# Eight-core Perceiver block: the last pair of heads is divided before it is turned and mixed, and the channel attention's queue is thinned

**Profile.** The page is one execution under the profiler, slowest core; times in us unless marked ns, Lnnn a source line. Parts: engine busy times, 40 slices in busy tenths (PEclk is TensorE's granted clock), DMA queues, the critical chain, the costliest instruction groups (busy, mean ns, idle before and its releaser), DMA issues.

```text
span 241.3 us, 4043 instructions; the slowest of 8 cores (237.4 to 241.3 us)
## 1 busy us (share of the span) xinstructions
PE 217.5 (90%) x1648; PEld 158.0 (66%) x1648; DVE 143.9 (60%) x322; ACT 93.3 (39%) x203; POOL 7.1 (3%) x14
## 2 busy tenths in 40 slices
PE   8668699798897999999989899888999989999994
PEld 8325685567895898898845575667843344877462
DVE  1316926656599999999967977764151135237300
ACT  3011143158848777875631643204112113012320
POOL 1000000131000000000000000000000010000000
PEclk9999979999999999999999999997999999999999
DMA  6999999899999999090438999999999999930000
GB/s 159 302 328 324 332 344 315 279 304 301 250 341 330 341 353 338 39 340 11 174 91 242 301 225 297 382 348 331 329 336 262 385 321 287 281 157 0 0 3 22
DMA packets 8462, 60.96 MB, mean 253 GB/s; under 512 B 1764, under 2 KB 2532, under 8 KB 5500
## 3 DMA queue, kind: packets, MB, share of 16 engines
q1 hardware_dynamic: 8364, 60.64, 77.7%
q10 hardware_dynamic: 80, 0.07, 0.1%
HBM read 60.57 MB, written 0.13 MB: 252 GB/s over the span
## 4 chain that ended last, share of the span: by engine, by line
PE 73%; DVE 9%; DMA 9%; ACT 3%; SPq 3%; issue 2%; DVEq 0%; ACTq 0%
PE ps L250 63%; DMA wkr<-in_wkr 9%; PE ps L369 4%; DVE fw L470 1%; DVE fw_q L471 1%; PE ps L980 1%; DVE aE L1391 1%; DVE a_st L1386 1%; DVE s_st L1293 1%; PE ps L299 1%; ACT ET L434 1%; PE ps L723 1%; PE ps L760 1%; ACT Ex L1119 1%; PE ps L905 1%
## 5 line engine op out<-in xcount | busy, mean ns | idle before, releaser
L250 PE MATMUL ps<-kv,ET 128*128 128x128 f32 x208 | 26.9, 275 | 0.0
L250 PEld LDWEIGHTS ps<-kv,ET 128*128 128x128 f32 x208 | 25.3, 192 | 0.0
L434 ACT COPY ET<-ps 128x512 f32<-128x512 f32 (+2 forms) x32 | 16.8, 536 | 14.2 <-PE ps L369 12.3
L471 DVE TENSOR_TENSOR fw_q<-fw,fr_m 128x1024 bf16<-128x1024 f32 x17 | 20.8, 1225 | 0.6
L470 DVE TENSOR_TENSOR fw<-fw,fr_m 128x1024 f32<-128x1024 f32 x17 | 20.8, 1225 | 0.6
L1119 ACT ACTIVATE Ex<-ps,s_st 128x804 f32<-128x804 f32 (+2 forms) x24 | 16.7, 708 | 6.7 <-DVE s_st L1296 6.6
L460 ACT ACTIVATE fr_m<-fw 128x1024 bf16<-128x1024 f32 x18 | 19.2, 1064 | 0.0
L369 PE MATMUL ps<-head,Ex 128*128 128x128 f32 x104 | 16.5, 276 | 2.2 <-ACT ET L434 1.6
L1293 DVE TENSOR_REDUCE s_st<-ps 128x1 f32<-128x804 f32 (+2 forms) x24 | 15.7, 703 | 3.0 <-PE ps L250 2.9
L250 PE MATMUL ps<-head 128*128 128x128 f32 x114 | 17.0, 301 | 0.0
L250 PEld LDWEIGHTS ps<-head 128*128 128x128 f32 x114 | 15.4, 211 | 1.9 <-issue 1.7
(11 more groups left out here) (235 smaller groups left out, 388.4 us busy)
## 6 DMA issues: line engine op xcount, KB each, us to landing
wq<-in_wq SPq DMA_DIRECT2D x4, 1024.0 KB, 16.5
wo<-in_wo SPq DMA_DIRECT2D x2, 2048.0 KB, 24.3
gwv<-in_gwv SPq DMA_DIRECT2D x2, 2048.0 KB, 19.7
gwk<-in_gwk SPq DMA_DIRECT2D x2, 2048.0 KB, 14.8
gwo<-in_gwo SPq DMA_DIRECT2D x2, 2048.0 KB, 25.3
kcq<-in_kcq SPq DMA_DIRECT2D x2, 1536.0 KB, 19.3
fw<-in_fgate SPq DMA_DIRECT2D x1, 3072.0 KB, 13.7
fw<-in_fup SPq DMA_DIRECT2D x1, 3072.0 KB, 22.0
```

The lines of the kernel that those rows point to most:

```text
L250: return pe.matmul(o, lhsT, rhs, start=first, stop=last, skip_group_check=True)
L434: act.copy(ET[:, 4 * k:4 * k + w, :].rearrange("p j r -> p (j r)"), ps[:, 4 + n % 2, 0:w * P]).then_inc(S["et_ready"], 1)
L471: dve.tensor_tensor(fw_q[:, d // NFD, d % NFD, :], pair_of(fw, d), mark, ALU.subtract).then_inc(S["fr_whole"], 1)
```

**Timings so far.**

| what | value |
|---|---|
| time, median of 3 runs (lowest to highest) | 251.66 us (242.7 to 252.59) |
| the profiled execution's own time / span of its slowest core | 243.09 us / 241.3 us |
| spans of the eight cores | 237.4 to 241.3 us |
| busy, share of span: TensorE (PE), VectorE (DVE), ScalarE (ACT) | 90%, 60%, 39% |
| chain that ended last, by engine | PE 73%, DVE 9%, DMA 9%, ACT 3% |
| ACT copies ET<-ps of 128x512 (32 of them, mean) | 536 ns |
| 109.0 to 117.0 us: PE, DVE, ACT busy | 7.54, 7.79, 5.43 us |
| 117.0 to 121.5 us: PE, DVE, ACT busy | 4.14, 4.36, 2.19 us |
| 121.5 to 125.5 us: PE, DVE, ACT busy | 3.32, 1.92, 1.05 us |
| 125.5 to 132.9 us: PE, DVE, ACT busy | 7.40, 5.66, 1.85 us |
| granted clock of TensorE in all these stretches | 1.00 |

**Computes.**

```python
# latent cross attention: 16 heads, context length 1601, latent size 128
attn = jax.nn.softmax(scores, axis=-1)
ctx_c = jnp.einsum('bhsl,bld->bhsd', attn, kv_r)
ctx_lat = jnp.einsum('bhsd,hkd->bhsk', ctx_c, w_kc_kv)
x = x + ctx_lat.transpose(0, 2, 1, 3).reshape(Bv, Sv, H * K) @ Wo.T
# attention over the 512 channels of the normed x
q = jnp.einsum('bcl,ml->bcm', x, Wq) + bq      # k, v alike
attn = jax.nn.softmax(jnp.einsum('bcl,bcm->blm', q, k) * scale, axis=-1)
out = jnp.einsum('bcm,blm->bcl', v, attn)
```

**Change tried.** For pair 7 alone, ScalarE multiplies the exponentials in `Ex` by the reciprocals of the sums, in place and in three pieces, before they are turned; the turns wait for these pieces. The mix of pair 7 has its operands swapped, so it comes out turned, and one plain copy brings it to `ctxT`: `pv_copy` and `turn_ctx` of that pair are gone. The output product of pair 6 is issued in two halves, one ahead of pair 7's `project` and one behind it. In the channel attention `keep_warm(pe, 3, 3)` is gone; the scaling of the bias `a_bias` by VectorE stands ahead of the layer norm; and the rounding step of 128x1024 is issued as two halves, one ahead of the wait for the q, k products and one behind the three `aqkv` instructions.

```diff
         if n == 0:
             pe.wait_ge(S["cleared"], 2)
-        if k < 2:
+        if g == NP0 - 1 and k < 3:
+            pe.wait_ge(S["e_scaled"], k + 1)
+        elif k < 2:
             pe.wait_ge(S["exp_ready"], 2 * g + 1 + k)
...
         for j in et_blocks(k):
-            ins = mm(pe, ps[:, mix_bank(g), (g % 2) * P:(g % 2 + 1) * P], ET[:, j, :], kv[:, j, :], j == 0, j == NL - 1)
+            own, keys = ET[:, j, :], kv[:, j, :]
+            if g == NP0 - 1:
+                own, keys = keys, own
+            ins = mm(pe, ps[:, mix_bank(g), (g % 2) * P:(g % 2 + 1) * P], own, keys, j == 0, j == NL - 1)
...
-    def project_out(pe, g):
+    def project_out(pe, g, heads=range(2)):
...
-        for gg in range(2):
+        for gg in heads:
...
-    def ctx_copy(act, bank):
-
-        act.wait_ge(S["et_full"], 4 * NP0 + 1)
-        act.copy(ctxT, ps[:, bank, 0:P]).then_inc(S["et_ready"], 1)
+    def scale_last(act):
+
+        g = NP0 - 1
+        act.wait_ge(S["sum_ready"], NP0)
+        for c0, c1 in ((0, 4 * P), (4 * P, 8 * P), (8 * P, L)):
+            act.activation(Ex[:, g % 2, c0:c1], Ex[:, g % 2, c0:c1], ACT.Copy, scale=l_rs[:, g:g + 1]).then_inc(S["e_scaled"], 1)
+
+    def ctx_copy(act):
+
+        g = NP0 - 1
+        act.wait_ge(S["pv_full"], NP0)
+        act.copy(ctxT, ps[:, mix_bank(g), (g % 2) * P:(g % 2 + 1) * P]).then_inc(S["et_ready"], 1)
...
-    def round_step(dve, step):
+    def round_step(dve, step, half=0):
...
-            link(dve.tensor_tensor(pair_of(fw, d), pair_of(fw, d), mark, ALU.add))
+            own = slice(half * FQ, (half + 1) * FQ)
+            link(dve.tensor_tensor(pair_of(fw, d)[:, own], pair_of(fw, d)[:, own], mark[:, own], ALU.add))
...
         mix(pe, g, 2)
         mix(pe, g, 3)
-        project_out(pe, g - 1)
-        turn_ctx(pe, g, 4, 0).then_inc(S["et_full"], 1)
+        project_out(pe, g - 1, (0,))
         project(pe, g)
+        project_out(pe, g - 1, (1,))
         project_out(pe, g)
         keep_warm(pe, 2, 2)
...
         ins.then_inc(S["aproj_full"], 1)
-        keep_warm(pe, 3, 3)
...
                 lat_copy(act, g - 1)
+                if g + 2 == NP0:
+                    scale_last(act)
                 round_sizes(act, (R_PAIR[g + 1] if g + 2 < NP0 else R_TAIL - 2) - 1)
-        pv_copy(act, NP0 - 1)
-        ctx_copy(act, 4)
+        ctx_copy(act)
         lat_copy(act, NP0 - 1)
...
         round_whole(dve, R_TAIL)
+        dve.wait_ge(S["small_loaded"], 16 * 6)
+        dve.tensor_scalar(a_bias[:, 0, :], a_bias[:, 0, :], SC0, None, ALU.mult)
         layer_norm(dve, 1)
...
-        dve.wait_ge(S["small_loaded"], 16 * 6)
         dve.wait_ge(S["rs_ready"], 2)
...
-        dve.tensor_scalar(rs_sc, rs[LOW], SC0, None, ALU.mult)
-        link(dve.tensor_scalar(a_bias[:, 0, :], a_bias[:, 0, :], SC0, None, ALU.mult))
+        link(dve.tensor_scalar(rs_sc, rs[LOW], SC0, None, ALU.mult))
         round_step(dve, 0)
+        round_step(dve, 1, 0)
         dve.wait_ge(S["aproj_full"], 1)
...
-        round_step(dve, 1)
+        round_step(dve, 1, 1)
         channel_max(0)
```

More of the change, by code:

```diff
@@ L232, in perceiver @@
              "q_full q_copied qT_full qT_ready qb_full qb_used qr_added qrT_full qrT_ready qrd_full qrd_ready qabs_full qabs_lead qabs_ready kv_part "
-             "kv_ready kvT_full kvT_lead kvT_ready s_full max_ready exp_ready sum_ready et_full et_ready pv_full pv_copied lat_full lat_ready "
+             "kv_ready kvT_full kvT_lead kvT_ready s_full max_ready exp_ready sum_ready e_scaled et_full et_ready pv_full pv_copied lat_full lat_ready "
              "o_full aproj_full aproj_ready v_scaled av_full av_ready as_full as_max as_exp as_prob at_full at_act at_dve "
```

**Forecast.** The prediction took one chain in TensorE's order, from the last pair's mix to the first channel maximum, as the bound. Gains of 0.95 and 0.8 us (sum 1.75 to 1.9), from the slow-end median 251.66, gave 249.8 us, range 240.2 to 251.6.

**Outcome.** Faster: a run takes 0.71% less time than it did.

The changed kernel takes 242.23 us (median of 22 runs, 240.31 to 269.78); the kernel before, run beside it, 243.81 us (22 runs, 242.16 to 257.55). The ratio is 0.9929 with a 95% interval of 0.9904 to 0.9953: 0.7% faster, or 0.0071 x 243.81 = 1.73 us (1.15 to 2.34), within 2%. A part of the executions of either kernel is some 3% or more longer because the cores of a die run at a lower clock; two of the three first runs of before were such, which is why their median was 251.66 us, and the ratio leaves them out.

The account below looks back on a forecast made before the run.

Parts of the forecast that it names:

- both terms: End of the last pair, 0.95 us gained, and channel attention, 0.8 us; sum given as 1.75 to 1.9 us.
- the end where the median before lies: Level of the time: three runs before spread from 242.7 to 252.59 us; the forecast took the median's end, predicting 249.8 us.
- The end of pair 7: Last pair's mix to its last product: one copy lets projection start near 120.35 us, last product near 121.55; 0.95 us gained.
- the half product: Second half of the other pair's output product, behind the projection: 0.54 us, covering the copy of `latT`.
- The channel attention: Scores to first maximum: without idle products (0.94 us) and with half a rounding step ahead of the maximum, 0.8 us gained.
- The costs: Scalings, some 1.8 us of ScalarE under pair 6's mix; bias about 0.4 us and rounding slip 0.2 us in VectorE's idle time.
- The strongest other side: Removing filler lowers TensorE's clock behind, or scalings delay the turns: 253.5 us at 3 us lost; slower by over 2%, chance 0.03.
- everything behind shift along: Work behind the channel attention is mostly bound by TensorE and moves with the sum of 1.75 to 1.9 us.

**Why the prediction was right about the change and wrong about the time.**

**The forecast of the change held.** It was 1.75 to 1.9 us, 0.75%, from two independent places; measured were 0.71% (ratio 0.9929, 0.9904 to 0.9953), and 1.98 us on every core's timeline. That the timed gain, 1.73 us, is nearer to the forecast than the 1.98 us is partly luck: both terms were a little too small, and a wait that the forecast left out takes some back on some cores (1.60 us on the slowest core of the profile). The main cause of the faster time is that two stretches in which TensorE did no work that the result needed, or waited, on the chain that sets the end, became shorter. In the first, at the end of pair 7, the path from its mix to the copy of x lost a copy and a turn, and half of another product moved under the remaining copy: 18.09 us from the pair's first exponential to the copy of x became 16.98 us, 1.11 us. In the second the three idle products stood in TensorE's order right ahead of the scores: 9.26 us to the first channel maximum became 8.39 us, 0.87 us. With the pair's part alone only the first fell (ratio 0.9964), with the channel's part alone only the second (ratio 0.9943), and both to the same hundredths as together.

**The step that failed is the level of the time.** The prediction noticed that the three runs of before spread from 242.7 to 252.59 us and took "the end where the median before lies", 251.66 us, hence 249.8 us. Measured over 22 runs, the kernel before has a median of 243.81 us and only 6 of them are above 246 us; the kernel after has 242.23 us. The time fell inside the range (240.2 to 251.6 us), which is 11.4 us wide, but the point was 7.6 us too high, more than four times the gain in question, and read against 243.81 us it forecasts a kernel 6 us slower. The profile had the answer: its own execution took 243.09 us, with all eight cores between 237.4 and 241.3 us and a granted clock of 0.977 or more. A sum made from that profile belongs to that execution's time: 243.09 - 1.8 = 241.3 us.

**The end of pair 7, taken as 0.95 us, was 1.11 us.** The start of the projection came out to 0.01 us (forecast 120.35, found 120.36 us on the clock of before). Two terms behind it were mis-sized. The larger is the half product: it was taken as half of a lone row of 1.08 us, 0.54 us, but four more matmuls of the same kind in a row cost only 0.43 us (a row of four recorded matmuls takes 0.65 us, of eight 1.08, of twelve 1.52; 1.08 - 0.65 = 0.43). About 0.22 us of each lone row is paid once. The projection likewise was taken as its row of 0.66 us, but the next product started 0.59 us behind it (119.16 to 119.75 us). So the last product started near 119.75 + 0.43 + 1.20 = 121.38 us on the clock of before, against 121.55 forecast. The Trainium skill, page "TensorE: Matmul & The Clock Gate", keeps latency and spacing apart in the sections "Single matmul latency" (for bf16) and "Back-to-back issue gap"; the f32 rows here agree in kind. With pair 6's product put back whole ahead of the projection, the stretch took 17.41 us, 0.43 us longer: that is the value of the halving, and 0.68 us is that of dividing ahead and mixing turned.

**The channel attention, taken as 0.8 us, was 0.87 us, and nearly all of it is the idle products.** With them alone put back the stretch was 9.26 us again. The halved rounding step, which the prediction named beside them ("with only half a rounding step ahead of the maximum"), is worth the last 0.05 us: with the step whole and the idle products gone the stretch took 8.43 to 8.45 us, where it took 8.39 us with both.

**The costs stayed off the path, with little to spare.** The scalings took 2.00 us of ScalarE for 1.8 estimated, under TensorE's mix of pair 6, and the turns behind them started no later (112.44 + 1.20 = 113.64 us, as before); the rounding behind them slipped by 0.2 us as forecast. VectorE's 1.74 us of idle time ahead of the layer norm had been held to be room enough, and was: 1.11 us of it went with the earlier x, 0.41 to the bias, 0.2 to the slip, and 0.07 us was left between the bias's end at 121.75 us and the norm's start at 121.82 us.

**The strongest other side did not come.** It was that without filler the granted clock falls behind the channel attention, or that the turns wait for the scalings. The granted clock from 120 to 140 us is 1.00 on all eight cores in both kernels, and the stretch behind the maximum stays at 8.28 to 8.30 us. (The price that was put on this side, 253.5 us at 3 us lost, does not follow from the forecast's own terms: 251.66 + 3 is 254.7 us, 249.8 + 3 is 252.8 us.) The forecast also had everything behind shift along. That missed a wait that the earlier work can run into: the load of the scales `fsc` is issued behind the `aqkv` instructions, and VectorE uses the scales in the next block. The idle products lay between those two points, so removing them takes 0.87 us from the time in which the load may land, while the load takes as long as before (the medians of the eight cores are 9.3 us in the mean before, 9.2 us after); on the slowest core after, VectorE waited 1.86 us for it. Counted over the traces taken with this load in its old place, 11 of 32 cores without the idle products were held up there, 0.41 us in the mean of all 32, against 4 of 24 cores with them, 0.11 us in the mean. That some tenths of the 1.98 us are given back this way is likely but not shown in time: with the load moved forward the waits vanished on all eight cores, and the timed ratio (0.9995, 0.9933 to 1.0056) was too uncertain to tell.

**What to carry to other kernels.**

Products that only keep TensorE busy cost nearly their full time (here 0.87 of 0.94 us) where the next product's inputs are ready; look at what released the consumer of the next real product, and if it is TensorE the filler is on the path. At the end of a pipelined loop the last item has nothing to hide its chain under: work that can be done ahead (here the division, under the mix of the pair before) and a half of a neighbour's product under each copy shorten it. Take the level of a forecast from the time of the execution that the profile shows, and with eight cores compare stretches between two marks core by core: 0.05 us can be read so, while the span of the slowest core moves by more than a microsecond by chance.

**What the runs showed of the hardware.**

- The stretches of fixed work repeat to 0.01 or 0.02 us on all eight cores and in all eight profiled executions, while the start of pair 7's exponentials varies from 102.86 to 105.84 us between the cores of one execution (before), and to 108.87 us in a later one. The slowest core is chosen by that start, the wait for `fsc` and the clock in the next block.
- One fall of TensorE's granted clock in the next block costs 1.25 us of the span, and it hits one to six of the eight cores of an execution with the same instructions there. In all eight profiled executions the cores with a mean granted clock of 0.93 from 156 to 180 us are those that need 94.8 to 95.1 us from the first product scaled with `fsc` to the end of the span; the others need 93.5 to 93.8 us.
- A row of 128x1024 f32 on VectorE takes 1.20 to 1.23 us, two halves 0.67 to 0.69 us each: halving it costs some 0.15 us of VectorE's time (0.69 + 0.67 - 1.21).
